# Keys by way of DRAM and attention two heads at a time, in an eight-core sequence block on Trainium2

## The chip, the cores and the metric

The kernel runs on the 8 NeuronCores of one Trainium2 chip, every core with the same program and its own share of the tokens; nothing is exchanged between cores. The metric is the device time in microseconds (us) of the slowest core.

## The reference

Four conditioned blocks follow one another on x of shape (2, 1024, 256), with a condition vector of 64 numbers for each of the two sequences. The third block has the attention that is changed here (16 heads of 16 channels, all 1024 tokens as keys):

```python
x = _L0(x, cond)   # RMS norm, 256 -> 2*1024, GELU gate, int8 activations, ternary 1024 -> 256, residual
x = _L1(x, cond)   # adapter 256 -> 128 -> 256, whose weights are generated from cond, residual
# L2
q, k, v = split(a @ W_q.T), split(a @ W_k.T), split(a @ W_v.T)     # a = gamma * rmsnorm(x) + beta
attn = softmax(scale * einsum('bnqd,bnkd->bnqk', q, k))
x = x + alpha * (einsum('bnqk,bnkd->bnqd', attn, v) reshaped) @ W_o.T
x = x + alpha2 * swiglu(gamma2 * rmsnorm(x) + beta2)
x = _L3(x, cond)   # layer norm, tanh(cond) added, scale and bias
```

## The kernel before

A core owns 256 query tokens (2 tiles of 128) of one sequence and computes L0, L1 and the keys and values of L2 for all 1024 tokens of it (8 tiles). All is in float32; products that need its precision split each operand into a rounded high part and a low remainder (the names end in H and L) and add three passes, high-high, low-high and high-low (`passes`).

The tokens go through the adapter and the projections in three parts, `SUBS = ((0, 4), (4, 2), (6, 2))`: tiles 0 to 3, 4 and 5, 6 and 7. Each engine runs its own list of steps in a fixed order, written out by hand; semaphores join the lists. PSUM has 8 banks of 512 float32 columns.

For the scores each head has a slot of 64 rows, `SLOT`. Rows 0 to 47 hold three copies of its 16 channels (for keys high, high, low; for queries high, low, high), so that one matmul of 64 rows forms the three-pass product. In rows from 48 on the keys hold 1 and then 0, and the queries the negated row maximum and then 0, so that the second score product already has the maximum taken off. Two heads (j = 0, 1) share the 128 partitions of `KS[P, PAIRS, S]` and `QS[P, PAIRS, OWN]`: 8 pairs.

- `project(n)` makes K and V of one token tile in a bank (tokens on partitions), or Q of the two own tiles. `projected(n)` on ScalarE and `projected_low(n)` on VectorE place them in `KT`, `QT` (128 tokens x 16 heads x 64) and `VS`.
- `turn(n)` on TensorE transposes `KT` and `QT` into the layout above, four 128x128 transposes to a bank: 4 turns for Q, 16 for K, by `TURNS`. ScalarE or VectorE copies the bank to `QS` or `KS` (`turned`).
- Units by `attention_plan`: "M" forms 512 columns of scores of one head (queries on partitions) and VectorE takes their negated maxima (`NM2`); `negate(p)` reduces them over the keys into `QT`; "T" turns a pair of `QT` with the maxima in it again into `QS`; "O" and "W" turn the attention's output. A pair of heads has 8 units M. Before the exponentials begin, pairs 0 and 1 have all their maxima (16 units) and pairs 2 and 3 those of the first 512 keys (8 units); the other 40 units lie beside the exponentials.
- The exponentials are 64 steps (4 groups of 4 heads, 4 pieces of 256 keys, 4 heads): a score product of 512 columns in one of four banks, an exponential on ScalarE from PSUM to `PT`, and after four of them `weigh`, 16 matmuls with V into bank 7.
- SyncE issues every DMA, in one order. In the first 30 us these are loads with 128 partitions as destination, but for two: a first piece of `smallSB`, and the rest of it, `smallSB[:, D:]`, 64 partitions of 7 KB each, behind x, xT, the four pieces of `RAW` and `downRaw` (4.2 MB together) and ahead of the pieces of `ring`. After the projections it waits for `proj_mm` 7 and then loads `woRaw`, `ghRaw` (four pieces) and `ooRaw`, the weights of what follows. GpSimd splits them after the last turn (`turn_mm`).

```python
EXP_BANKS = (4, 5, 6, 3)
def unit_bank(n):
    return 3 - n % 2 if n < BESIDE else (n + 1) % 3
```

## Time and profile before

| | us |
|---|---|
| median of 3 runs (231.69 to 244.33) | 236.43 |
| the profiled execution | 233.3 |
| its span on the slowest core (core 3) | 231.5 |
| spans of the eight cores | 221.4 to 231.5 |
| core 3: TensorE busy / VectorE / ScalarE / GpSimd | 200.6 / 141.5 / 106.9 / 59.4 |
| DMA, core 3 | 28.42 MB |

A span runs from a core's first instruction to its last; the profiled execution took 1.8 us more than its longest span. Times in the rows below count from the start of core 3's span. In that span L0 lasts to about 116 us, the projections and turns to 154.7, the exponentials to 199.6, and the output projection, the SwiGLU and L3 to the end.

### The profile page before, as it was taken

What the parts mean: (1) busy time and instruction counts of PE and PEld (TensorE: products, weight loads), DVE (VectorE), ACT (ScalarE), POOL (GpSimd) and SP (SyncE); (2) the same over time, 40 slices, a digit from 0 to 9 for tenths busy, and PEclk for the clock granted to TensorE, in tenths of its full rate; (3) what the DMA queues carried; (4) which work ended last, traced back from release to release, by engine and by line L of the source; (5) the groups of instructions that cost most, each with busy time, mean ns of one, the idle gap of its engine ahead of it and who ended that gap; (6) DMA issues with size and microseconds to landing.
All of it is one profiled execution on the core that took longest, in us unless ns stands there. A gap on an engine that the chain in (4) does not pass through costs nothing.

```text
span 231.5 us, 3871 instructions; the slowest of 8 cores (221.4 to 231.5 us)
## 1 busy us (share of the span) xinstructions
PE 200.6 (87%) x1529; PEld 144.5 (62%) x1529; DVE 141.5 (61%) x265; ACT 106.9 (46%) x217; POOL 59.4 (26%) x60
## 2 busy tenths in 40 slices
PE   4844599999999997798499998999999997989990
PEld 4722478667766764586388666666565644559990
DVE  2622399339629392799836778678988821046554
ACT  2141721233222231346447765668868798622110
POOL 1002000002101040834340341029999500010003
PEclk9987599799999999999979999999999999999999
DMA  4999998559679999000000089000000000000001
GB/s 120 260 221 248 380 367 283 193 185 284 212 217 277 316 327 357 7 0 0 0 3 0 1 215 353 25 0 0 3 1 3 0 3 0 3 0 0 3 0 45
DMA packets 7937, 28.42 MB, mean 123 GB/s; under 512 B 1008, under 2 KB 2480, under 8 KB 5616
## 3 DMA queue, kind: packets, MB, share of 16 engines
q1 hardware_dynamic: 7920, 28.19, 39.4%
q8 instruction: 12, 0.20, 0.3%
q14 instruction: 5, 0.04, 0.1%
HBM read 27.92 MB, written 0.26 MB: 122 GB/s over the span
## 4 chain that ended last, share of the span: by engine, by line
PE 60%; DVE 13%; DMA 12%; ACT 7%; issue 4%; SPq 2%; POOL 1%; POOLq 0%; DVEq 0%; ACTq 0%
PE PS L1019 14%; DMA RAW<-in_upT 8%; PE PS L980 8%; PE PS L1184 6%; PE PS L1231 6%; PE PS L1386 5%; PE PS L1038 5%; PE PS L1152 3%; DMA ring<-in_genT 3%; DVE NM L906 3%; ACT PT L659 3%; PE PS L1342 3%; PE PS L1060 3%; DVE XN L779 1%; DVE HID L823 1%
## 5 line engine op out<-in xcount | busy, mean ns | idle before, releaser
L906 DVE TENSOR_REDUCE NM<-PS 128x1 f32<-128x512 f32 (+1 forms) x64 | 41.4, 686 | 9.8 <-PE PS L1184 9.7
L659 ACT ACTIVATE PT<-PS 128x512 f32<-128x512 f32 x64 | 33.8, 617 | 5.0 <-PE PS L1342 4.7
L1019 PE MATMUL PS<-upH,HH 128*128 128x512 f32 x64 | 22.9, 440 | 9.7 <-ACT HID L559 5.1
L559 ACT ACTIVATE HID<-PS,st 128x512 f32<-128x512 f32 x16 | 10.9, 685 | 33.2 <-PE PS L1019 26.5
L1184 PE MATMUL PS<-KS,QS 64*128 64x256 f32 (+1 forms) x96 | 24.3, 365 | 1.7 <-DVE NM L906 1.1
L383 POOL TENSOR_SCALAR st<-st 128x4 f32<-128x4 f32 (+2 forms) x8 | 1.5, 192 | 86.6 <-ACT junk L475 29.4
L813 DVE SCALAR_TENSOR_TENSOR HID<-PS,st,HID 128x512 f32<-128x512 f32 x16 | 12.0, 747 | 17.7 <-PE PS L1019 17.6
L1019 PE MATMUL PS<-upH,HL 128*128 128x512 f32 x64 | 21.1, 413 | 0.0
L1019 PEld LDWEIGHTS PS<-upH,HH 128*128 128x128 f32 x64 | 11.7, 204 | 15.0 <-ACT upH L551 8.9
L1019 PE MATMUL PS<-upL,HH 128*128 128x512 f32 x64 | 20.8, 407 | 0.0
L1184 PEld LDWEIGHTS PS<-KS,QS 64*128 64x128 f32 x96 | 13.3, 184 | 10.1 <-issue 5.6
L1231 PE MATMUL PS<-PT,VS 128*32 128x256 f32 x256 | 17.1, 385 | 1.5 <-ACT OTS L647 1.1
L1038 PE MATMUL PS<-ring,cond 128*32 128x256 f32 x256 | 17.1, 398 | 1.2 <-DMA ring<-in_genT 1.2
L1342 PE MATMUL PS<-QS,KS 64*128 64x256 f32 x128 | 17.1, 311 | 0.9 <-ACT PT L659 0.9
L1019 PEld LDWEIGHTS PS<-upH,HL 128*128 128x128 f32 x64 | 12.9, 201 | 3.0
L1342 PEld LDWEIGHTS PS<-QS,KS 64*128 64x128 f32 x128 | 11.9, 185 | 4.5 <-ACT PT L659 2.5
L1019 PEld LDWEIGHTS PS<-upL,HH 128*128 128x128 f32 x64 | 12.4, 197 | 3.5 <-DVE upL L723 0.8
L566 ACT ACTIVATE QTS<-PS 128x1024 bf16<-128x1024 bf16 x8 | 8.2, 1023 | 11.1 <-PE PS L1050 11.1
L723 DVE TENSOR_TENSOR upL<-RAW,upH 128x1024 fp32r<-128x1024 f32 x4 | 4.9, 1226 | 11.9 <-ACT upH L551 11.9
L1038 PEld LDWEIGHTS PS<-ring,cond 128*32 128x32 f32 x256 | 7.3, 111 | 7.7 <-issue 2.3
L551 ACT ACTIVATE upH<-RAW 128x1024 fp32r<-128x1024 f32 x4 | 4.2, 1052 | 16.8 <-DMA RAW<-in_upT 16.8
L1231 PEld LDWEIGHTS PS<-PT,VS 128*32 128x32 f32 x256 | 6.8, 109 | 7.3 <-ACT PT L659 2.8
(195 smaller groups left out, 418.7 us busy)
## 6 DMA issues: line engine op xcount, KB each, us to landing
ring<-in_genT SPq DMA_DIRECT2D x16, 1024.0 KB, 7.8
RAW<-in_upT SPq DMA_DIRECT2D x4, 512.0 KB, 12.2
ghRaw<-in_ghT SPq DMA_DIRECT2D x4, 512.0 KB, 8.6
XTR<-in_xT SPq DMA_DIRECT2D x2, 512.0 KB, 13.2
X<-in_x SPq DMA_DIRECT2D x2, 512.0 KB, 16.7
downRaw<-in_downT SPq DMA_DIRECT2D x1, 1024.0 KB, 20.1
ooRaw<-in_outT SPq DMA_DIRECT2D x1, 1024.0 KB, 10.4
qkvRaw<-in_qkvT SPq DMA_DIRECT2D x1, 768.0 KB, 9.6
```

What stands on the lines that cost most here:

```text
L559: nc.scalar.activation(HID[:, t % 2, half * W:(half + 1) * W], PS[:, (2 * u) % 3, :], ACT.Gelu, scale=rs0[:, t:t + 1]).then_inc(gelu_made, 1)
L566: nc.scalar.activation(QTS[:, v % 2, :, :].rearrange("p f n -> p (f n)"), PSB[:, 0:FF], ACT.Copy).then_inc(qt_read, 1)
L659: nc.scalar.activation(PT[:, e % PTS, :], PS[:, EXP_BANKS[e % 4], :], ACT.Exp, scale=0.25).then_inc(exp_made, 1)
L813: nc.vector.scalar_tensor_tensor(h, PS[:, (2 * u + 1) % 3, :], rs0[:, t:t + 1], h, ALU.mult, ALU.mult).then_inc(hid_made, 1)
L906: nc.vector.tensor_reduce(dst, src, AX.X, ALU.max, negate=True).then_inc(s1_read[bank], 1)
L980: mm = nc.tensor.matmul(dst, stationary[a], moving[b_], start=(first and n == 0), stop=(last and n == 2))
L1019: mm = nc.tensor.matmul(PS[:, n % 3, :], (HH, HL)[a][c][:, k, cols], (upH, upL)[b_][:, k, w:w + W], start=(a, b_, k) == (0, 0, 0), stop=(b ...
L1038: mm = nc.tensor.matmul(PS[32 * j:32 * j + 32, 4 + d // PIECES, 0:D], cond2[:, 32 * e:32 * e + 32], ring[:, d % RING, first:first + D], st ...
L1184: mm = nc.tensor.matmul(PS[:, bank, cols], QS[rows, p, P * a:P * a + P], KS[rows, p, keys], start=True, stop=True)
L1231: mm = nc.tensor.matmul(PS[32 * h:32 * h + 32, 7, 0:OWN], VS[:, kt, 4 * g + h, :], PT[:, (4 * J + h) % PTS, OWN * kk:OWN * kk + OWN], star ...
L1342: mm = nc.tensor.matmul(PS[:, EXP_BANKS[(e + j) % 4], OWN * kk:OWN * kk + OWN], KS[rows, p, P * kt:P * kt + P], QS[rows, p, :], start=True ...
L1386: mm = nc.tensor.matmul(PS[:, 5 + f % 3, OWN * vg:OWN * vg + OWN], (ghH, ghL)[a][:, k, ws], (A5H, A5L)[b_][:, k, :], start=(a, b_, k) == ( ...
```

## The change

1. K is projected with channels on partitions: `PROJ` lists nine projections (K of tokens 0 to 511 in two, of 512 to 767 and 768 to 1023 in one each; V of two tiles each, four times; Q). Its high and low parts stand in `KH` and `KL` (128 channels x 2 x 1024 tokens). For each part u of the tokens SyncE writes both to a scratch tensor in DRAM and reads them back to `KS`: six DMAs with a destination of 16 partitions each. The 16 turns of K and their copies go. Rows from 48 of `KS` are set to 1 by four memsets of GpSimd (`key_ones`) ahead of everything; the zero rows of the queries cancel what is 1 below row 48.
2. A unit M has both heads of a pair: 1024 columns in two neighbouring banks and one maximum over them, 32 instead of 64. Ahead of the exponentials there are now 18 such units (pairs 0 and 1 whole, the first 512 keys of pairs 2 to 6), in two places in turn, banks 2-3 and 0-1; the 14 others lie beside the exponentials and all use banks 0-1.
3. An exponential takes both heads' 1024 columns, 32 instead of 64, in two places (banks 3-4 and 5-6). The units T turn two pairs at once, 4 instead of 8.
4. Order: on TensorE K of tokens 0 to 511 comes first, then V, Q and the rest; the wait for `k_in[0]` stands ahead of the first unit M, the waits for `k_in[1]` and `k_in[2]` ahead of the units that need these keys. The K projection of tokens 768 to 1023 comes after the first two units M. The weight loads on SyncE come after all of `scatter_keys` and wait for `proj_mm` 9. GpSimd no longer waits for `turn_mm`.

```diff
-PTS = 8
+PTS = 4
+PROJ = (("K", 0, 0, 0), ("K", 0, 1, 1), ("V", 0, 0, 5), ("Q", 0, 0, 7), ("V", 0, 2, 5),
+        ("K", 1, 0, 7), ("V", 1, 4, 5), ("K", 2, 0, 4), ("V", 2, 6, 6))
+TURNS = ((0, 0, 0), (2, 1, 1), (4, 0, 0), (6, 1, 1))
-EXP_BANKS = (4, 5, 6, 3)
+EXP_BANKS = (3, 5)
+PLACES = (2, 0)
 EARLY = 2
-AHEAD = 2
+AHEAD = 5
+    steps = [[m[2][:1], m[2][1:], m[3][:1], m[3][1:], [], turn[1:2], m[4][:1], []],
+             [m[4][1:], m[5][:1], m[5][1:], [("O", 0, 0, 0)], m[6][:1], turn[2:3], m[6][1:], m[7][:1]],
+             [m[7][1:2], m[7][2:3], m[7][3:], [("O", 1, 0, 0)], [], turn[3:], [], []],
+             [[], [("W", 0, 0, 0)], [], [("O", 2, 0, 0)], [], [], [], []]]
+def unit_place(n):
+    if n < BESIDE:
+        return n % 2
+    return int(KINDS[n] == "M")
...
-            sp.wait_ge(proj_mm, 7)
+            def scatter_keys(u):
+                first, n = SUBS[u]
+                tokens = slice(P * first, P * (first + n))
+                made = (2, 4, 5)[u]
+                for part, (src, sem_) in enumerate(((KH, high_made), (KL, low_made))):
+                    sp.wait_ge(sem_, made)
+                    sp.dma_start(kd[part, :, tokens].rearrange("(m c) t -> c m t", c=P),
+                                 src[:, :, tokens].bitcast(F32)).then_inc(k_out[part], 16)
+                sp.wait_ge(ks_ones, RING)
+                for part in range(2):
+                    sp.wait_ge(k_out[part], 16 * (u + 1))
+                    rows = kd[part, :, tokens].rearrange("(p j d) t -> j d p t", d=DH, j=2)
+                    for j in range(2):
+                        for r in ((0, 1), (2,))[part]:
+                            row = SLOT * j + DH * r
+                            sp.dma_start(KS[row:row + DH, :, tokens].bitcast(F32), rows[j]).then_inc(k_in[u], 16)
+            for u in range(NS):
+                scatter_keys(u)
+            sp.wait_ge(proj_mm, len(PROJ))
             sp.dma_start(woRaw[:, :, :], woT).then_inc(ld_wo, 16)
...
+            def key_ones(s):
+                gp.wait_ge(gen_mm, 2 * PIECES - RING + s + 1)
+                nc.gpsimd.memset(KS[:, 2 * s:2 * s + 2, :].bitcast(F32), 1.0).then_inc(ks_ones, 1)
...
-            gp.wait_ge(turn_mm, len(TURNS))
...
+                    nc.scalar.activation(PT[:, e % PTS, :], PS[:, bank:bank + 2, :].rearrange("p b n -> p (b n)"),
+                                         ACT.Exp, scale=0.25).then_inc(exp_made, 1)
...
+                if kind == "K":
+                    for c in ((m,) if u == 0 else range(KD)):
+                        dst = PS[:, bank, 0:width[u]] if u == 0 else PS[:, bank, width[u] * c:width[u] * (c + 1)]
+                        cs = slice(P * c, P * c + P)
+                        for k in range(KD):
+                            mm = passes(dst, (qkvH[:, k, cs], qkvL[:, k, cs]), (AH[u][:, k, :], AL[u][:, k, :]),
+                                        k == 0, k == KD - 1)
...
+            turned_stacks(len(TURNS) - 1)
+            pe.wait_ge(k_in[0], 96)
             units(first_units[:2])
             project(7)
             project(8)
+            units(first_units[2:])
+            units(ahead_units)
+            pe.wait_ge(k_in[1], 96)
+            units(second_units)
+            pe.wait_ge(k_in[2], 96)
+            units(last_units + before)
```

## Rows read from the trace of the kernel before

**Rows 1.** The page: busy time of each engine, share of the span, instructions.

```profile
PE 200.6 (87%) x1529; PEld 144.5 (62%) x1529; DVE 141.5 (61%) x265; ACT 106.9 (46%) x217; POOL 59.4 (26%) x60
```

**Rows 2.** Stages of core 3: from:to, length, busy time of five engines, clock, DMA share, GB/s.

```profile
116.30:154.70 38.40, 36.65 (x203) 26.71 (x201) 26.37 (x52) 24.48 (x54) 8.54 (x12) 0.97 0.29 90
154.70:199.60 44.90, 41.89 (x471) 25.25 (x470) 28.64 (x55) 37.61 (x76) 27.15 (x17) 1.00 0.01 2
199.60:231.50 31.90, 25.71 (x183) 22.87 (x183) 15.90 (x42) 5.96 (x18) 2.66 (x6) 1.00 0.03 9
```

**Rows 3.** Groups by form: busy us, mean ns of one, idle before.

```profile
L659 ACT ACTIVATE PT<-PS 128x512 f32<-128x512 f32 x64 | 33.8, 617 | 5.0 <-PE PS L1342 4.7
L906 DVE TENSOR_REDUCE NM<-PS 128x1 f32<-128x512 f32 x32 | 21.1, 687 | 6.1 <-PE PS L1184 6.1
L820 DVE TENSOR_REDUCE st<-HID 128x1 f32<-128x1024 f32 x8 | 9.8, 1219 | 0.2
L1152 PE MATMUL PS<-identF,KT 128*128 128x128 f32 x64 | 9.8, 281 | 0.0
L542 ACT ACTIVATE KS<-PS 128x512 fp32r<-128x512 f32 x15 | 8.7, 595 | 4.9 <-PE PS L1152 4.7
L566 ACT ACTIVATE QTS<-PS 128x1024 bf16<-128x1024 bf16 x8 | 8.2, 1023 | 11.1 <-PE PS L1050 11.1
```

**Rows 4.** Timelines of VectorE, ScalarE and TensorE: start us, us, what, how many.

```profile
161.90 1.88 DVE L906 TENSOR_REDUCE NM<-PS 128x1 f32<-128x512 f32 x3
194.45 4.03 ACT L659 ACTIVATE PT<-PS 128x512 f32<-128x512 f32 x8 [0.58 <-PE PS L1342]
132.40 0.51 PE L1184 MATMUL PS<-KS,QS 64*128 64x512 f32 x2
132.83 0.50 PE L980 MATMUL PS<-qkvH,AH 128*128 128x512 f32 x1
150.64 0.49 PE L1184 MATMUL PS<-KS,QS 64*128 64x512 f32 x1
151.06 0.66 PE L1152 MATMUL PS<-identF,KT 128*128 128x128 f32 x4
160.31 0.51 PE L1342 MATMUL PS<-QS,KS 64*128 64x256 f32 x4
160.65 0.41 PE L1184 MATMUL PS<-KS,QS 64*128 64x512 f32 x3
161.45 1.07 PE L1231 MATMUL PS<-PT,VS 128*32 128x256 f32 x16
```

**Rows 5.** The chain that ended last, in the projections: start us, us, what.

```profile
116.71 2.31 PE PS L980 x6
...
119.46 1.44 PE PS L980 x12
```

**Rows 6.** Stages as in Rows 2: clock at 115 us, and three stretches full of loads.

```profile
20.00:24.00 4.00, 0.71 (x4) 0.25 (x2) 0.00 (x0) 0.00 (x0) 0.00 (x0) 0.88 1.00 219
24.00:30.00 6.00, 4.22 (x10) 3.42 (x11) 3.07 (x4) 4.21 (x5) 0.00 (x0) 0.51 1.00 397
115.20:118.60 3.40, 3.40 (x13) 2.64 (x11) 1.71 (x4) 0.91 (x4) 0.91 (x2) 0.50 0.00 0
137.00:144.00 7.00, 6.25 (x36) 3.98 (x34) 5.43 (x9) 4.16 (x7) 2.44 (x3) 1.00 1.01 348
```

**Rows 7.** DMA issues: how many, KB each, median us to landing.

```profile
smallSB<-in_smallW SPq DMA_DIRECT2D x1, 448.0 KB, 20.0
woRaw<-in_woT SPq DMA_DIRECT2D x1, 256.0 KB, 4.2
out<-Y SPq DMA_DIRECT2D x2, 128.0 KB, 1.7
```

**Rows 8.** SyncE's timeline: the four issues of `ghRaw`.

```profile
132.43 3.44 SPq L359 DMA_DIRECT2D ghRaw<-in_ghT  x4
```

**Rows 9.** GpSimd's timeline at 103 us.

```profile
103.12 2.34 POOL L422 MEMSET VS<- 128x2048 f32 x1
```

More of the change, by code:

```diff
@@ L293, in build @@
         s1_mm = sem("s1_mm")
-        s1_read = [sem(f"s1_read{i}") for i in range(4)]
+        s1_read = [sem(f"s1_read{i}") for i in range(len(PLACES))]
         neg_made = sem("neg_made")
@@ L1134, in project @@
                 mm.then_inc(proj_mm, 1)
             def turn(n):
-                kind, first, p, pairs, bank, _ = TURNS[n]
-                if n == 0:
-                    pe.wait_ge(hid_made, 2 * NT)
-                    pe.wait_ge(low_made, Q_UNIT + 1)
-                if kind == "K":
-                    pe.wait_ge(low_made, {0: 5, 4: 7, 6: 9}[first])
-                earlier = [m for m in range(n) if TURNS[m][4] == bank]
+                p, bank, _ = TURNS[n]
+                pe.wait_ge(low_made, 3)
@@ L1144, in turn @@
+                earlier = [m for m in range(n) if TURNS[m][1] == bank]
                 if earlier:
-                    engine = TURNS[earlier[-1]][5]
+                    engine = TURNS[earlier[-1]][2]
                     pe.wait_ge(turn_read[engine], turn_reads(engine, earlier[-1]))
-                for a in range(pairs):
-                    for i in range(4 // pairs):
+                for a in range(2):
+                    for i in range(OT):
                         heads = slice(2 * (p + a), 2 * (p + a) + 2)
-                        src = QT[:, i, heads, :] if kind == "Q" else KT[:, (first + i) , heads, :]
-                        col = (W // pairs) * a + P * i
+                        col = OWN * a + P * i
@@ L1170, in units @@
             def units(us):
-                for kind, p, q, c, j in us:
+                for kind, p, q, c in us:
                     n = unit[0]
@@ L1176, in units @@
                         turned_at[kind, p] = n
-                    if bank_uses(n) >= 2:
-                        pe.wait_ge(s1_read[bank], bank_uses(n) - 1)
+                    if place_uses(n) >= 2:
+                        pe.wait_ge(s1_read[unit_place(n)], place_uses(n) - 1)
                     if kind == "M":
                         first, tiles = SUBS[c]
-                        rows, keys = slice(SLOT * j, SLOT * j + SLOT), slice(P * first, P * (first + tiles))
+                        keys = slice(P * first, P * (first + tiles))
@@ new lines, in units @@
+                        continue
+                    if kind == "T":
+                        pe.wait_ge(neg_made, 2 * p + 2)
+                        for a in range(2):
+                            for i in range(OT):
+                                src = QT[:, i, 4 * p + 2 * a:4 * p + 2 * a + 2, :].rearrange("p h e -> p (h e)").bitcast(F32)
+                                col = OWN * a + P * i
+                                mm = nc.tensor.transpose(PS[:, bank, col:col + P], src, identF[:, :])
@@ L1202, in residual @@
             def residual():
-                last = max(n for n in range(unit[0]) if unit_bank(n) == X2_BANK)
-                pe.wait_ge(s1_read[X2_BANK], bank_uses(last))
+                last = max(n for n in range(unit[0]) if unit_place(n) == 1)
+                pe.wait_ge(s1_read[1], place_uses(last))
                 nc.tensor.matmul(PS[:, X2_BANK, :], identF[:, :], X[:, 0:OT, :].rearrange("p a d -> p (a d)"),
@@ L1304, in _ @@
-            units(first_units[6:])
-            turn(6)
-            turned_stacks(3)
-            units(second_units[:2])
-            turn(7)
-            turn(8)
-            units(second_units[2:])
-            turn(9)
-            turned_stacks(7)
-            units(last_units[:2])
-            turn(10)
-            turn(11)
-            units(last_units[2:])
-            turn(12)
-            units(ahead_units[:2])
-            turn(13)
-            units(before)
-            for n in range(14, 20):
-                turn(n)
-                units(ahead_units[n - 12:n - 11])
@@ L1367, in _ @@
             pe.wait_ge(xb5_made, 1)
-            for n in range(unit[0] - 3, unit[0]):
-                pe.wait_ge(s1_read[unit_bank(n)], bank_uses(n))
+            pe.wait_ge(s1_read[0], place_uses(unit[0] - 1))
             for i in range(OT):
```

357 lines of the change are left out of this document (158 added, 199 removed), and 4 rows, old and new, of the table TURNS.

## The prediction

> **What bounds the kernel now.** I read the page's busy times first: no engine is idle enough to be free, TensorE leads with 87% [rows 1]. Then the stages, since an average over stages says little [rows 2]. From 116.3 to 154.7 us, projections and turns, TensorE is busy 36.7 of 38.4 us; from 154.7 to 199.6, the exponentials, 41.9 of 44.9, with ScalarE at 37.6 and VectorE at 28.6 behind it. Only these two stages, 83.3 us, are touched; 31.9 us of tail follow unchanged [rows 2]. The groups by form then give durations [rows 3], and the timelines give what a further instruction costs where they follow one another without a gap [rows 4]. The DMA share is 0.29 and 0.01 in the two stages [rows 2], so a transfer looks free there; whether it is depends on how soon its data are wanted, and this is where the prediction is decided.
>
> **Prices.** VectorE: three maxima over 512 columns take 1.88 us, one alone 0.69, so each further one takes 0.60 [rows 3, 4]. 512 more columns cost 1.219 - 0.687 = 0.53 [rows 3], so a maximum over 1024 takes 1.22, and 1.13 in a row. ScalarE: eight exponentials in 4.03 us, one alone 0.62, so 0.49 each [rows 3, 4]; 1024 columns take 1.02 alone [rows 3] and, with 0.43 more for 512 columns, 0.92 in a row. TensorE: two units M of 512 columns, one for each head, take 0.43 us (132.40 to 132.83), and one unit alone ahead of a transpose takes 0.42 (150.64 to 151.06) [rows 4]: the two heads' products run side by side when they are neighbours. The same holds for the score products: four of 256 columns take 0.34 us when more products of 64 rows follow (160.31 to 160.65) [rows 4], and I take 0.43 when `weigh` follows. `weigh` costs 1.0 (1.07 less the overlap of its end) [rows 4].
>
> **What goes.** 16 turns of K: 64 transposes, 9.8 us of TensorE, and 16 copies, 15 of them of ScalarE at 0.6 [rows 3]. These stand on the path: TensorE is the bound of that stage. VectorE saves 32 x (1.20 - 1.13) = 2 us and ScalarE 32 x (0.98 - 0.92) = 2 us. The K and V projections stay the same columns: 8 x 6 x 512 before; 12 x 512 + 24 x 256 for K and 48 x 256 for V after. No gain or loss.
>
> **What comes, up to the first unit M.** The first K projection starts at 116.7 at half clock (0.50 granted) and takes 2.31 us [rows 5, 6]; the second has the same columns as the twelve products of Q, 1.44 [rows 5]. So K of tokens 0 to 511 is there at 120.5, and its high half in `KH` at 121.1 (a copy of 0.6 [rows 3]). SyncE issues the write, 3.44 / 4 = 0.86 [rows 8]. It lands after some 4 us: 128 KB stored take 1.7, 256 KB loaded take 4.2 [rows 7], and this is 512 KB; I take 126, bounds 124.5 and 127.5. The low half runs 1 us behind.
>
> Then six reads with 16 partitions each bring 96 rows x 8 pairs x 512 tokens x 4 bytes = 1.57 MB. Their rate is the disputed price. Loads with 128 partitions run at 348 and 397 GB/s [rows 6]. But from 20 to 24 us the DMA engines are just as full (share 1.00) and move only 219 [rows 6]. What sits there is by my inference the load of `smallSB`, the only large one with 64 partitions: it stands behind 4.2 MB in the queue, is issued at 9 us and lands 20.0 later [rows 7]. So half the partitions gave about half the rate. For 16 partitions the nearest row gives one bound, no further fall, 219 GB/s and 7.2 us (or 397 and 4.0, if that stretch was slow for another reason); proportion gives the other, 55 GB/s and 28.6 us. I take the geometric middle, 110 GB/s: 14.3 us. With 1 us for the first byte, `k_in[0]` is complete at **141.5**.
>
> The Trainium skill speaks here against the change: "SBUF — State Buffer", section "Door 1: The DMA port swizzle (why `[64,N]` ≈ `[32,N]`)", says that a DMA's rate follows how many of 16 ports its partitions reach, 328 GB/s for 128 partitions, 196 for 64 and 104 for 16 at 1 MiB each; and "Can I just issue two DMAs to hit both halves?" says that two such DMAs hardly add. By that page the reads would take 15.1 us, an estimate; the trace agrees at 64 partitions (219) and shows nothing at 16.
>
> What hides it? TensorE has the second K, V, Q, the adapter's rest, K of tokens 512 to 767 and four turns of Q. Walking the four lists from 120.5: V, Q and V (3 x 1.44) with the adapter's products and a turn reach 126.2; the adapter's last part and the halves it needs 128.1; K of tokens 512 to 767 129.6; its copy, then the squares of the last two tiles, which now stand behind that copy, 131.3; GpSimd's rstd 132.6; `normed(2)` and the copy of turn 1 on VectorE 134.0; turn 3 and its copy 135.3. This is an estimate (products at the prices above, small steps at 0.3 to 1.1), against 132.4 for the first unit before [rows 4]. So 26 us of issue, landing and rate stand against 14.8 us of cover (120.5 to 135.3), and TensorE is idle for 6 us. It then starts at half clock, as it did at 115.2 after a pause [rows 6].
>
> **From the first unit M to the first exponential.** VectorE is now the bound: TensorE needs 0.43 a unit (0.86 at half clock) against 1.13. Unit 0: products 141.5 to 142.4, maximum to 143.6. Then stands `input_halves(2)` in VectorE's list, 1.4, to 145.0, on which K of tokens 768 to 1023 waits; that and V take 2.9 + 1.4 us of TensorE, to 149.3. The 16 units left run from 149.9: 15 x 1.13 + 1.22 = 18.2, to 168.1. Negating 0.4, the turn T 0.7, its copy 0.6: the first score product of the exponentials is at **169.9**, against 154.7 before [rows 2]: **+15.2**. (VectorE had done 24 of 64 units by then; now it has done 36 of 64.) The later transfers are hidden in this picture: 0.79 MB each, 7.2 us; the second's write is queued in the DMA engines behind the first's reads, lands near 143.5 and is complete at 152.5, wanted at 163; the third follows the K projection, written by 153.5, complete at 162.5, wanted at 165.5, thin cover of 3 us. At 55 GB/s both would be late, +7 more.
>
> SyncE's queue: the weight loads move from 132.4 [rows 8] to about 157. Their 3.3 MB at 348 GB/s [rows 6] end near 173, GpSimd's splits of them (27 us of busy time [rows 2]) near 190, wanted from 200 on: nothing. The four memsets, 2.34 each [rows 9], fall between the last pieces of the generator and the split of the projection weights, which they may push by up to 0.6 us; the K projection starts 15 us later. I price them at nothing.
>
> **The exponentials.** Per piece of 256 keys (two steps now, four before) TensorE needs 0.34 + 0.43 + 1.0 = 1.77, ScalarE 1.83; with the hand-over I take 1.95. Each unit M adds 0.43, T 0.5, O and W 0.37. The plan's 16 pieces then give 9.2, 10.5, 9.5 and 8.3 for the four groups, 37.5. But units M have one place here: from one to the next TensorE must leave 0.43 + 1.22 + 0.1 = 1.75 us, and where one stands in an odd step and the next in the following even step (four times) only 0.8 pass: 4 x 0.95 = 3.8. That stall is priced from nothing (if ScalarE's lag covers it) to 3.8; I take 3.8, as VectorE's 1.22 is sure. With 1.1 for the last `weigh`: 42.4, against 44.9 [rows 2]: **-2.5**.
>
> **Sum.** 233.3 + 15.2 - 2.5 = **246.0 us**, 5.4% over the profiled execution, whose own time is 1.3% under the median of 236.4; against that median it would be 4% more. The sum is in the profiled execution's terms. A change under 2% can't be told from none here.
>
> **Rivals.** (1) The round trip is hidden: the reads run at 219 GB/s or more, `k_in[0]` is there at 134.3. Then VectorE still must do 18 units and 1.4 us ahead of the exponentials: first score product at 161.8, +7.1, less 2.5: 237.9. For it: only one stretch shows the low rate. Against: that stretch was full. (2) Not slower: as (1), and the stall for the single place isn't there, because VectorE's 14 units fall in the time in which TensorE waits for ScalarE anyway, so the exponentials take 37.5 + 1.1 and not 42.4: 7.1 - 6.3 = +0.8, 234; if the maxima also run without the gap at `input_halves`, 232. It decides where the reads exceed 1.57 MB in 8.3 us, 190 GB/s. The full load of the path by 18 x 1.13 us of VectorE is why I see no way to gain 2%. (3) Reads in proportion to partitions, 55 GB/s: first unit at 156, 260; with the third transfer late, 267.
>
> **How the numbers follow.** Forecast 0.68, its own range 241 to 251 (a rate of 85 to 150 GB/s is -4 to +4 us, the stall -4 to 0, landing +-1.5); rival 1 0.14, rival 2 0.08, rival 3 0.10. The range takes in rival 1 and half the way to rival 3, 237 to 256. Slower by over 2%, above 238: the forecast, rival 3 and half of rival 1, 0.85. Within 2%: the other half and nearly half of rival 2, 0.11. Faster 0.04.
>
> **What would show it.** In the profile after: each KS read with 16 partitions landing about 2.4 us after the one before; a stretch with a DMA share near 1 at about 110 GB/s; TensorE idle ahead of the first unit M, released by a DMA, for about 6 us, with the clock at 0.50 behind it; maxima of 1024 columns at 1.22 us, 18 in a row with hardly a gap; exponentials of 1.02. I am wrong if the first unit M isn't released by the DMA, if the later `k_in` also hold TensorE, or if the exponentials' stage is far from 42 us.

## The result and the profile after

The changed kernel takes **249.6 us** (median of nine runs, 247.8 to 252.1), the kernel before 236.3 beside it (ten runs); the ratio is **1.072**, with a 95% interval of 1.065 to 1.079. The forecast was 246.0, range 237 to 256, slower: the sign and the path of K held, the term of the exponentials did not. Medians are over all executions, while a ratio compares only those of both kernels in which no group of four cores ran slower at a lowered clock; `no_trip` had one such execution, and so has no ratio.

Where the time went, as a table. P0 is the start of the first K projection, M the first unit M, E the first score product of the exponentials, W the start of the last product of the last `weigh`. Each number is the median over the eight cores of one profiled execution, read from the first and last starts of these instructions; the rows of the experiments are told further down.

| kernel | P0 | P0 to M | P0 to E | E to W | W to the end | median span |
|---|---|---|---|---|---|---|
| before | 114.2 | 16.0 | 38.4 | 44.5 | 32.3 | 230.4 |
| after | 114.4 | 23.3 | 52.8 | 44.8 | 32.3 | 245.6 |
| no_trip | 114.9 | 19.4 | 49.1 | 45.0 | 32.2 | 239.2 |
| wide_reads | 112.1 | 19.2 | 48.1 | 44.7 | 32.3 | 236.8 |
| direct | 113.1 | 19.6 | 49.9 | 45.1 | 32.3 | 238.7 |
| warm | 113.3 | 24.4 | 53.0 | 45.3 | 32.3 | 243.1 |
| ahead3 | 113.3 | 22.9 | 48.1 | 51.2 | 32.3 | 243.9 |
| ahead6 | 113.0 | 23.0 | 54.8 | 41.8 | 32.3 | 241.7 |
| halves | 112.3 | 22.9 | 52.4 | 44.3 | 32.3 | 239.8 |
| warm_all | 112.8 | 24.3 | 52.7 | 43.4 | 32.3 | 240.7 |
| best | 113.2 | 24.0 | 54.6 | 39.9 | 32.3 | 239.1 |
| exp_pairs | 112.4 | 15.8 | 38.2 | 45.8 | 32.3 | 229.3 |
| exp_pairs2 | 113.6 | 15.8 | 38.3 | 43.2 | 32.3 | 227.7 |
| pairs_warm | 112.6 | 16.8 | 39.2 | 43.2 | 32.3 | 227.2 |

P0 moves by some us from one execution to the next with the arrival of the first loads, so the stages are compared and not the spans. The kernels in which nothing of the exponentials was changed against after (no_trip, wide_reads, direct, warm) have 44.7 to 45.3 from E to W, so a difference of 0.3 us there is no finding. The change costs 14.4 us between P0 and E and saves nothing in the exponentials (+0.3); ahead and behind it nothing moved.

The rows of after are those of core 1, the slowest. Its page: busy times, and from the 40 slices the granted clock and the DMA's rate.

```profile
PE 197.2 (80%) x1501; PEld 143.1 (58%) x1501; DVE 141.9 (57%) x230; ACT 93.2 (38%) x156; POOL 64.1 (26%) x60
PEclk9975589999999999997999557555599999999997
GB/s 132 192 226 244 294 355 297 208 267 241 268 226 320 302 377 23 0 0 0 71 181 122 145 120 167 239 356 4 0 3 0 3 0 3 1 3 0 0 3 44
```

TensorE and ScalarE have less to do than before (200.6 and 106.9 [rows 1]) and the kernel is slower: the work that went is not what it waits for now. Seven slices in a row, in which K comes back and the maxima run, have the clock at 5 to 7; three slices in a row in which K comes back move only 122, 145 and 120 GB/s.

The same stages as in [rows 2], and shorter stretches of them: from:to, length, busy times (and counts) of TensorE, its weight loads, VectorE, ScalarE and GpSimd, clock, DMA share, GB/s.

```profile
118.20:170.70 52.50, 35.15 (x185) 25.96 (x184) 32.60 (x44) 12.87 (x27) 13.73 (x14) 0.70 0.77 166
170.70:216.00 45.30, 39.03 (x457) 23.37 (x458) 20.09 (x27) 35.05 (x40) 20.84 (x14) 0.90 0.00 1
...
130.00:136.00 6.00, 4.03 (x33) 3.82 (x33) 2.72 (x4) 2.96 (x8) 2.21 (x4) 0.96 1.07 121
136.00:140.80 4.80, 1.30 (x7) 0.90 (x5) 0.69 (x1) 1.02 (x2) 0.00 (x0) 0.50 1.06 166
...
152.50:162.00 9.50, 6.80 (x18) 2.59 (x18) 9.50 (x9) 0.00 (x0) 0.91 (x1) 0.50 1.08 229
...
170.70:179.80 9.10, 7.29 (x56) 5.16 (x56) 4.38 (x5) 4.10 (x5) 8.94 (x6) 0.50 0.00 0
179.80:190.00 10.20, 9.09 (x122) 5.53 (x120) 6.52 (x10) 8.47 (x10) 9.91 (x7) 1.00 0.01 2
```

The first line answers to the first of [rows 2]: 52.5 us instead of 38.4, TensorE busy 35.2 of them. From 130 to 136 us the DMA engines are full (1.07) at 121 GB/s, a third of the 348 and 397 of [rows 6]. From 152.5 to 162 VectorE is busy 9.50 of 9.50 us: the new bound. And the clock is at half (1.2 of 2.4 GHz) from 152.5 to 179.8 (0.50 from 162 to 170.7 too), nine us into the exponentials.

The chain that ended last, from P0 to E: start us, us, what.

```profile
118.24 2.90 PE PS L997 x12
...
121.17 0.61 ACT KH L557
121.79 4.23 DMA k_channels<-KH
...
128.36 12.45 DMA KS<-k_channels
...
140.95 0.81 PE PS L1207 x2
141.78 1.23 DVE NM L928
...
144.38 5.21 PE PS L997 x24
149.59 0.47 PE PS L1207 x2
150.09 17.07 DVE NM L928 x15
...
168.84 1.10 PE PS L1218 x4
...
170.70 0.80 PE PS L1350 x4
```

This is the forecast's walk nearly line by line: write, reads, first unit M, the gap of `input_halves(2)`, the projections of the last keys, and sixteen maxima with no gap. TensorE's own timeline has 3.65 us of idle time ahead of the first unit M, released by the reads:

```profile
140.95 1.22 PE L1207 MATMUL PS<-KS,QS 64*128 64x512 f32 x4 [3.65 <-DMA KS<-k_channels]
```

Prices, from the groups by form (busy us, mean ns of one, idle before) and from the DMA issues (how many, KB each, median us to landing):

```profile
L684 ACT ACTIVATE PT<-PS 128x1024 f32<-128x1024 f32 x32 | 31.3, 1028 | 10.3 <-PE PS L1350 10.0
L928 DVE TENSOR_REDUCE NM<-PS 128x4 f32<-128x1024 f32 x16 | 19.4, 1223 | 12.8 <-PE PS L1207 12.8
L928 DVE TENSOR_REDUCE NM<-PS 128x2 f32<-128x1024 f32 x16 | 18.6, 1218 | 7.1 <-PE PS L1207 7.1
```

```profile
KS<-k_channels SPq DMA_DIRECT2D x6, 256.0 KB, 8.6
KS<-k_channels SPq DMA_DIRECT2D x12, 128.0 KB, 4.5
...
k_channels<-KH SPq DMA_DIRECT2D x1, 512.0 KB, 4.2
```

In the exponentials the chain has two kinds of pieces that the forecast did not have in this number: `weigh` (L1259) at half clock, and maxima (L928) on which TensorE waits.

```profile
176.61 1.86 PE PS L1259 x16
...
180.01 1.00 PE PS L1259 x16
...
192.74 1.24 DVE NM L928
...
194.02 0.54 PE PS L1207 x2
194.59 1.24 DVE NM L928
...
195.87 0.55 PE PS L1207 x2
196.44 1.24 DVE NM L928
```

There are seven such maxima in this stage's chain, the four from 192.74 on in a row, 1.85 us from one to the next.

### The profile page after: what moved, and what is told of

The parts are those of the page before. It is cut to its first block, busy times and chain, and to the rows that moved or that the text cites. A ratio compares the mean times of both kernels' runs of the same rounds, so it can differ in the third digit from the quotient of the medians.

```text
span 247.8 us, 3723 instructions; the slowest of 8 cores (239.3 to 247.8 us)
## 1 busy us (share of the span) xinstructions
PE 197.2 (80%) x1501; PEld 143.1 (58%) x1501; DVE 141.9 (57%) x230; ACT 93.2 (38%) x156; POOL 64.1 (26%) x60
## 4 chain that ended last, share of the span: by engine, by line
PE 49%; DVE 19%; DMA 18%; ACT 6%; issue 3%; SPq 2%; POOL 1%; POOLq 0%; DVEq 0%; ACTq 0%
PE PS L1036 13%; DVE NM L928 11%; DMA RAW<-in_upT 9%; PE PS L997 7%; DMA KS<-k_channels 5%; PE PS L1259 5%; PE PS L1391 5%; PE PS L1055 4%; PE PS L1350 3%; PE PS L1207 3%; DMA ring<-in_genT 3%; PE PS L1077 2%; ACT PT L684 2%; DMA k_channels<-KH 2%; ACT QTS L597 1%
## 5 line engine op out<-in xcount | busy, mean ns | idle before, releaser
L928 DVE TENSOR_REDUCE NM<-PS 128x2 f32<-128x1024 f32 (+1 forms) x32 | 37.9, 1220 | 19.8 <-PE PS L1207 19.8
L684 ACT ACTIVATE PT<-PS 128x1024 f32<-128x1024 f32 x32 | 31.3, 1028 | 10.3 <-PE PS L1350 10.0
L1036 PE MATMUL PS<-upH,HH 128*128 128x512 f32 x64 | 22.9, 441 | 12.0 <-ACT upH L582 8.9
L1207 PE MATMUL PS<-KS,QS 64*128 64x256 f32 (+1 forms) x96 | 20.5, 489 | 14.8 <-DVE NM L928 10.9
L423 POOL TENSOR_SCALAR st<-st 128x4 f32<-128x4 f32 (+2 forms) x8 | 1.5, 192 | 96.1 <-ACT junk L513 29.5
L1207 PEld LDWEIGHTS PS<-KS,QS 64*128 64x128 f32 x96 | 10.5, 250 | 24.8 <-DVE NM L928 18.3
L1036 PE MATMUL PS<-upL,HH 128*128 128x512 f32 x64 | 21.5, 420 | 0.0
L1259 PE MATMUL PS<-PT,VS 128*32 128x256 f32 x256 | 18.0, 401 | 0.5 <-ACT PT L684 0.5
L1055 PE MATMUL PS<-ring,cond 128*32 128x256 f32 x256 | 16.3, 384 | 0.9 <-DMA ring<-in_genT 0.9
L1350 PE MATMUL PS<-QS,KS 64*128 64x256 f32 x128 | 15.1, 328 | 1.2 <-ACT QS L668 0.8
L1036 PEld LDWEIGHTS PS<-upL,HH 128*128 128x128 f32 x64 | 13.0, 205 | 3.6 <-DVE upL L749 0.7
L1350 PEld LDWEIGHTS PS<-QS,KS 64*128 64x128 f32 x128 | 11.0, 211 | 4.9 <-issue 2.7
L597 ACT ACTIVATE QTS<-PS 128x1024 bf16<-128x1024 bf16 x8 | 8.2, 1023 | 11.2 <-PE PS L1067 11.2
L1259 PEld LDWEIGHTS PS<-PT,VS 128*32 128x32 f32 x256 | 6.9, 112 | 6.1 <-ACT PT L684 0.9
```

The lines of the kernel that those rows point to most:

```text
L597: nc.scalar.activation(QTS[:, v % 2, :, :].rearrange("p f n -> p (f n)"), PSB[:, 0:FF], ACT.Copy).then_inc(qt_read, 1)
L684: nc.scalar.activation(PT[:, e % PTS, :], PS[:, bank:bank + 2, :].rearrange("p b n -> p (b n)"), ACT.Exp, scale=0.25).then_inc(exp_made, 1)
L928: nc.vector.tensor_reduce(dst, src, AX.X, ALU.max, negate=True).then_inc(s1_read[place], 1)
L1036: mm = nc.tensor.matmul(PS[:, n % 3, :], (HH, HL)[a][c][:, k, cols], (upH, upL)[b_][:, k, w:w + W], start=(a, b_, k) == (0, 0, 0), stop=(b ...
L1055: mm = nc.tensor.matmul(PS[32 * j:32 * j + 32, 4 + d // PIECES, 0:D], cond2[:, 32 * e:32 * e + 32], ring[:, d % RING, first:first + D], st ...
L1207: mm = nc.tensor.matmul(PS[:, bank + j, cols], QS[rows, p, P * a:P * a + P], KS[rows, p, keys], start=True, stop=True)
```

## The experiments

Two questions were open: what sets the arrival of K, and why the exponentials did not get 2.5 us shorter. In all that follows P0, M, E, W are those of the table.

**no_trip: no transfer at all.**

```diff
-            for u in range(NS):
-                scatter_keys(u)
...
-            pe.wait_ge(k_in[0], 96)
+            pe.wait_ge(ks_ones, RING)
+            pe.wait_ge(low_made, 4)
```

> Leaves out the DRAM round trip: no write and no read of the keys, KS keeps the ones of its memsets, TensorE waits only for these. Times are counted from the first K projection (P0); in the changed kernel the first unit M is at P0 + 23.0 us and the first score product of the exponentials at P0 + 52.8, and the ratio to before is 1.072. Theory (the 16-partition reads hold up the first unit M, and the pause halves the clock for the K and V projections behind it): first unit at P0 + 19, exponentials at P0 + 46 to 47, ratio 1.042 to 1.048. Rival A (what costs is VectorE's 18 maxima ahead of the exponentials, the transfer is nearly hidden): exponentials at P0 + 51, ratio above 1.06. Rival B (the whole loss is the transfer): ratio 1.00 to 1.01.

Measured: 245.3 us median of four (241.3 to 248.2), beside 235.4 for the kernel before; only the stages are used. M comes at P0 + 19.4 instead of 23.3, E at 49.1 instead of 52.8, between the 46 to 47 of the theory and the 51 of rival A. The trip costs 3.7 us, and 10.7 of the 14.4 stay without it. So what hides the trip is 19.4 us long, not 18.6 as forecast, and the larger part of the loss is the order of the work and VectorE, as in rival 1. That rival put E at P0 + 45.1 (161.8 less 116.7), 4 too early. The cores tell most of it: two of them (3 and 5) do reach E at 46.1 and 46.2, the others at 47.6 to 49.9. On core 3 the granted clock did not fall between the first unit M and the 24 products that stand behind the first two maxima (1.00), on core 0 it did (0.51); the chains of the two, core 3 first:

```profile
137.26 3.13 PE PS L976 x24
```

```profile
136.45 4.41 PE PS L976 x24
```

On core 4 these products take 5.49 us. The same shows in the next two kernels: where they take 3.13 or 3.14 (cores 0 and 6 of wide_reads, core 7 of direct), M to E is 27.4 us and E comes at P0 + 46.1, where they take 5.49 (core 1 of wide_reads, core 0 of direct) M to E is 30.3 and E comes at 50.0. At full clock rival 1 would have cost 7.7 us, near its 7.1.

**wide_reads: the same bytes out of DRAM, landing in all 128 partitions.** The exponentials' scale is 0.0001 here, the rest is as in the changed kernel.

```diff
-                            sp.dma_start(KS[row:row + DH, :, tokens].bitcast(F32), rows[j]).then_inc(k_in[u], 16)
...
+                    for pair in ((0, 1, 2, 3), (4, 5))[part]:
+                        m = P * (pair % 2)
+                        sp.dma_start(KS[:, pair, tokens].bitcast(F32),
+                                     kd[part, m:m + P, tokens]).then_inc(k_in[u], 16)
```

> The same writes, and six reads of the same 256 KB and 128 KB behind the same semaphores, but each with 128 partitions as destination (a pair's whole column block) instead of 16. The keys are then in the wrong places, so the scores are meaningless; the exponentials take a scale of 0.0001 to stay finite. Theory (the rate follows the partitions of the destination): the reads end within 5 to 6 us of the first, ahead of TensorE's arrival, so first unit at P0 + 19, as without any transfer, ratio 1.042 to 1.048. Rival C (the rate is set by the small pieces of the scratch tensor's rows, by the write's landing or by eight cores reading DRAM at once): first unit stays at P0 + 22 to 23, ratio 1.065 to 1.075.

Measured: ratio 1.048 (1.033 to 1.062), 245.5 us; M at P0 + 19.2, E at 48.1: as with no transfer, and what its theory had. The reads of 256 KB now land 4.3 us after their issue instead of 8.6:

```profile
KS<-k_channels SPq DMA_DIRECT2D x6, 256.0 KB, 4.3
```

Same bytes, same queue, same write ahead of them: what is slow is the landing in 16 partitions. The trip as such fits into what hides it.

**direct: into 16 partitions, but not by way of DRAM.** The rows of W_k are put into the order (head of the pair, channel, pair), so that `KH[:, j]` holds for each channel the eight pairs in a row, and a sixteenth of `KS` is one transfer.

```diff
-                    sp.dma_start(kd[part, :, tokens].rearrange("(m c) t -> c m t", c=P),
-                                 src[:, :, tokens].bitcast(F32)).then_inc(k_out[part], 16)
...
+                for j in range(2):
+                    made = (1 + j, 4, 5)[u]
+                    for src, sem_, places in ((KH, high_made, (0, 1)), (KL, low_made, (2,))):
+                        sp.wait_ge(sem_, made)
+                        for r in places:
+                            row = SLOT * j + DH * r
+                            sp.dma_start(KS[row:row + DH, :, tokens].bitcast(F32),
+                                         src[:, j, tokens].bitcast(F32)).then_inc(k_in[u], 16)
```

> The transfer without the stay in DRAM: K's channels come out of the projection in the order head of the pair, channel, pair, so that each sixteenth of KS can be filled straight from KH or KL, again by transfers that end in 16 partitions, 1.57 MB for the first chunk. Theory (the rate into 16 partitions is 115 to 121 GB/s wherever the data come from; what the trip adds is the write of 4.2 us and the wait for it): the first transfers start at P0 + 3 us (P0: start of the first K projection) instead of P0 + 14, take 12.5 to 14 us, and are complete at P0 + 17 to 18, before TensorE is ready (P0 + 19.2, as with no transfer at all). So the first unit M comes at P0 + 19.2 to 20, the first score product of the exponentials at P0 + 48 to 49.5, the ratio is 1.04 to 1.05. Rival (a transfer between two places of the same memory pays at both ends, or small pieces of 2 KB from 128 partitions are slow as sources): complete at P0 + 23 or later, ratio 1.065 to 1.09.

Measured: ratio 1.039 (1.008 to 1.071), 244.8 us; M at P0 + 19.6, E at 49.9. The rate is the same as out of DRAM; two stretches of core 4, TensorE at full clock in both, columns as above:

```profile
124.00:128.00 4.00, 2.99 (x23) 2.58 (x22) 3.14 (x8) 2.01 (x5) 0.00 (x0) 1.00 1.08 121
128.00:132.00 4.00, 4.00 (x35) 3.78 (x33) 1.01 (x3) 2.26 (x7) 1.12 (x3) 1.00 1.08 120
```

So 120 GB/s is the price of 16 partitions wherever the data come from; what helped is the start at P0 + 3 instead of P0 + 8. This gives back 3.8 us up to M and 2.9 up to E, of a change that is otherwise whole.

**warm: products of no use in TensorE's pauses,** 16 ahead of the first unit M and two behind each later one, up to the last ahead of the exponentials.

```diff
+            pe.wait_ge(low_made, 4)
+            fill(16)
             pe.wait_ge(k_in[0], 96)
...
+                    units([one])
+                    fill(2)
```

> The changed kernel with products nobody reads: 16 of 512 columns ahead of the wait for the first keys, and two after each unit M that precedes the exponentials, all into a free bank, so that TensorE is never idle there. Theory (half clock costs twice: about 2.3 us in the K and V projections behind the first units, and some 2 us at the head of the exponentials, where my sum had gone by full clock): granted clock 1.00 from 135 us on, first unit unchanged at P0 + 23, exponentials at P0 + 50.5, their stage 42 to 43 us instead of 44.8, ratio 1.050 to 1.058. Rival A (VectorE bounds the stretch, the clock is hidden behind it): exponentials at P0 + 52.5, stage 44.5, ratio 1.068 to 1.072.

Measured: ratio 1.065 (1.056 to 1.074), 248.5 us; the mean clock of the cores, 0.87 to 0.91 in the changed kernel, is 0.93 to 0.95 here, but E stays at 53.0 and the exponentials take 45.3, near rival A. Two things cancel ahead of E. M to E is 28.4 us instead of 29.5. But M itself comes 1.0 us later: on cores 3 and 7 the chain reaches it through the sixteen fillers (5.28 and 3.91 us) and not through the reads. The fifteen maxima in a row take 17.07 us with the fillers as without: with VectorE busy without a gap, TensorE's clock does not matter there. The 24 products behind the first maxima have no filler ahead of them and still take 4.30 to 4.62 us, so this run says nothing of what full clock would be worth there. And the clock fell again behind the last of the fillers, in the wait for the turn of Q; the chain of core 3 in the first steps of the exponentials has `weigh` (L1263) at half clock as before:

```profile
169.25 1.86 PE PS L1263 x16
```

**warm_all: the same, and six products ahead of that turn, three behind it, two or three in each of the first three steps.**

```diff
+            fill(6)
             units(before)
+            fill(3)
...
+                    if e < 3:
+                        fill((2, 3, 3)[e])
                     units(steps[g][s])
```

> As warm (products of no use in TensorE's pauses from the first unit M on), and now also in the pauses behind which the clock fell there: 6 ahead of the first turn of Q (TensorE waits 1.96 us for the last maxima), 3 behind it, and 2 or 3 before the units M of the first three steps. Theory (the exponentials' stage misses my 42 us by half clock in its first 10 us: in the changed kernel the score products there take 0.80 instead of 0.43, a weigh 1.86 instead of 1.0, 2.9 us together on core 3; warm left that stretch at half clock, so its 45.3 says nothing against it): the stage falls to 42 to 42.8 us, first score product of the exponentials unchanged at P0 + 52.5 to 53, ratio 1.05 to 1.06. Rival (TensorE waits there for the single place of the maxima, whatever its clock): the stage stays at 44.5 or more, ratio 1.065 to 1.075.

Measured: ratio 1.055 (1.050 to 1.060), 246.8 us; the exponentials take 43.4 us, 1.4 less than in the changed kernel and 1.9 less than with warm. That is between the two expectations, 42.8 and 44.5. The chain of core 3: `weigh` (L1263) is back at 1.00, and the maxima (L928), 1.85 us apart, are what remains.

```profile
171.65 1.24 DVE NM L928
...
172.93 0.55 PE PS L1211 x4
173.50 1.24 DVE NM L928
...
178.47 1.00 PE PS L1263 x16
```

**halves: each unit M beside the exponentials is reduced bank by bank.**

```diff
+                            for j in range(2):
+                                dve.wait_ge(s1_mm, unit_signals(n) - 1 + j)
...
+                                nc.vector.tensor_reduce(*one, AX.X, ALU.max, negate=True).then_inc(
+                                    s1_read[place] if j else half_read, 1)
```

On TensorE the product into each of the two banks waits for the maximum of that bank alone.

> Beside the exponentials each unit M is reduced one bank at a time (two maxima over 512 columns, each freeing its own bank), everything else as in the changed kernel. Theory (the stage of the exponentials is 44.8 us and not 42 because TensorE stands still for the single pair of banks: 0.55 us of products, 1.24 of maximum, 1.85 a unit where units follow one another): the wait shrinks to the 0.69 of one half, the stage falls to 41 to 42.5 us, the ratio to 1.055 to 1.062. Rival (TensorE's own work, busy 39 of 44 us, and the half clock at its beginning set the stage): 44 us or more, ratio 1.067 to 1.077.

Measured: ratio 1.055 (1.042 to 1.068), 247.1 us, but by the stages only 0.5 us of it is in the exponentials (44.3), little more than the kernels differ there anyway. My theory of the wait for the place was too narrow. The chain of core 3 (L937 is the maximum of one bank, L1225 its product):

```profile
177.62 1.28 DVE NM L937 x2
...
178.94 0.38 PE PS L1225
```

Two maxima in a row take 1.28, as one over both banks takes 1.24, and TensorE still waits for both, as the score products stand behind the second bank's product in its list.

**ahead3 and ahead6: how many units M lie ahead of the exponentials.** `AHEAD` is 5 in the changed kernel, with 14 units beside; here 3 with 18 beside, and 6 with 12.

```diff
-AHEAD = 5
+AHEAD = 3
```

> AHEAD 3 instead of 5: 14 units M ahead of the exponentials instead of 18, 18 beside them instead of 14, everything else as in the changed kernel. By my prices: 4 x 1.13 = 4.5 us less ahead, 4 x 0.43 = 1.7 and two or three more stalls of 0.95 beside the exponentials, so exponentials at P0 + 48.3, their stage 48.5 to 49.5, ratio 1.060 to 1.070. Rival (a unit beside the exponentials costs nothing): stage unchanged at 44.8, ratio 1.053. Rival (each pays the whole wait for its one place, 1.75 us): stage 51 to 52, ratio 1.08.

> Two more units M (those of pair 7, first chunk) ahead of the exponentials and two fewer beside them, the opposite dose to AHEAD = 3. With units ahead at 1.18 us each and those beside at the 1.6 us that four more of them cost there: first score product of the exponentials at P0 + 55.1, stage 41 to 41.8 us, sum -0.8 us, ratio 1.064 to 1.072. If the last units beside are cheaper than the average (a wait that ScalarE's lag covers), stage 43 us or more, sum +0.5 to +2, ratio 1.074 to 1.08.

Measured: ahead3 has a ratio of 1.079 (1.070 to 1.089), ahead6 of 1.066 (1.053 to 1.079). From 3 to 5, E moves by 4.7 us and the exponentials by -6.4; from 5 to 6, by 2.0 and -3.0. So ahead3 came out as the second of its rivals (51 to 52) and ahead6 as expected. A unit M costs 1.0 to 1.2 us ahead of the exponentials and 1.5 to 1.6 beside them. The forecast had 1.13 and, with all its stalls, 0.43 + 3.8 / 14 = 0.70.

**exp_pairs and exp_pairs2: the exponentials' half of the change alone,** in the kernel before, K's path and the maxima untouched.

```diff
-EXP_BANKS = (4, 5, 6, 3)
+EXP_BANKS = (5, 6, 3, 4)
...
-                    act.wait_ge(s2_mm, e + 1)
...
+                    if s % 2 == 0:
+                        act.wait_ge(s2_mm, e + 2)
...
+                        nc.scalar.activation(PT[:, place:place + 2, :].rearrange("p a n -> p (a n)"),
+                                             PS[:, bank:bank + 2, :].rearrange("p b n -> p (b n)"),
+                                             ACT.Exp, scale=0.25).then_inc(exp_made, 2)
```

> The other half of the change by itself: the kernel before, K path and maxima untouched, only its exponentials take two banks at a time (1024 columns, 32 instead of 64). ScalarE's work falls from 64 x 0.617 / 0.49 to 32 x 1.02 / 0.92, 2 to 3 us less. If ScalarE's turn is what TensorE waits for in places (ScalarE holds 16% of the chain in that stage), the stage falls from 44.5 to 42.5 to 44 us, ratio 0.99 to 0.997. Rival (an exponential can start only when both heads' products are there and frees both banks at once, so the hand-over is coarser): 45 to 47 us, ratio 1.003 to 1.012.

Measured: ratio 1.008 (1.004 to 1.013), under 2%; the exponentials take 45.8 us, 1.3 more than before, as the rival had it. ScalarE's timeline on core 3 shows the copy of a group's sum, `OTS`, behind the third pair of the next group, where TensorE waits for it:

```profile
164.40 1.03 ACT L661 ACTIVATE PT<-PS 128x1024 f32<-128x1024 f32 x1
165.32 0.38 ACT L647 ACTIVATE OTS<-PS 128x256 f32<-128x256 f32 x1
```

exp_pairs2 has it one pair earlier:

```diff
-                    if s == 4 and g >= 1:
+                    if s == 2 and g >= 1:
```

> As exp_pairs, with the copy of a group's sum behind the second instead of the third pair of exponentials of the next group, where ScalarE had it behind its fifth single one. In exp_pairs the chain shows TensorE waiting 0.8 to 1.0 us for that copy in each of three groups. Theory (the loss of 1.3 us in the stage is this order and not the pairing): stage 43.5 to 44.5 us, ratio 0.993 to 1.0. Rival (the coarser hand-over itself costs): stage 45.3 or more, ratio 1.003 to 1.01.

Measured: ratio **0.993** (0.988 to 0.999), 234.3 us beside 234.0; the exponentials take 43.2 us. By the time this is no change, as it is under 2%; the stage shows the gain. The loss was the order and not the pairing. Pairing is worth 1.3 us there, with one copy in the right place; three copies in the wrong place cost 2.6.

**best: direct, ahead6, halves and warm_all together.**

> The changed kernel with everything that the runs found dear taken out at once: transfers straight from KH and KL (direct), two more units M ahead (ahead6), maxima beside the exponentials by banks (halves), TensorE kept at work in its pauses (warm_all). If the parts add: first score product at P0 + 51 to 52 (direct 49.9, ahead6 +2.1, halves none), stage 44.8 - 3.0 - 0.5 - 2.4 = 38.9, sum 90.4 against 97.5 of the changed kernel and 82.9 of the kernel before; ratio 1.025 to 1.04. So what is left would be VectorE's 20 maxima one behind another ahead of the exponentials, where the kernel before needs 24 half as long ones beside TensorE's turns. If they overlap (a clock that is high anyway, a stall that moves), ratio 1.04 to 1.055.

Measured: ratio 1.054 (1.047 to 1.062), 245.0 us. The exponentials take 39.9 us (38.9 expected), but E is at P0 + 54.6 instead of 51 to 52. The chain of core 4 has this ahead of the first unit M:

```profile
129.08 4.60 PE PS L1194 x16
```

These are the sixteen fillers ahead of the first unit M. With direct the keys are there by then, and nothing is left to fill: the fillers themselves stand on the path, and M comes at P0 + 24.0 instead of 19.6. Without them E would be at P0 + 50 to 52 and the ratio 1.035 to 1.045, by calculation from these 4.6 us and from the 51 to 52 expected; that was not run.

**pairs_warm: the pause ahead of the K projection filled.** exp_pairs2, and eleven products in TensorE's pause of 3 us ahead of the last `turn_quantised`.

```diff
+            pe.wait_ge(hid_made, 2 * NT - 1)
+            for _ in range(11):
+                nc.tensor.matmul(PS[:, 2, :], upH[:, 0, 0:P], upH[:, 0, 0:W], start=True, stop=True)
             turn_quantised(NT - 1)
```

> A kernel that may beat both: exp_pairs2 (the kernel before with paired exponentials, stage 43.2 us against 44.5) and eleven products of no use (0.22 us each at full clock) in TensorE's pause of 3.1 us ahead of the last turn of the quantised tile, which all cores have at 107 to 113 us and behind which their clock stands at 0.50 for 3 to 4 us, into the first K projection. Theory (half clock costs what it shows wherever TensorE is the bound): about 3.5 us at half clock become 1.8, so the whole kernel is 1.5 to 1.8 us shorter than exp_pairs2, ratio 0.984 to 0.989. Rival (what follows the pause waits for VectorE, ScalarE or GpSimd, not for TensorE, or the clock falls a little later instead): gain under 0.5 us, ratio 0.991 to 0.996.

Measured: ratio **0.993** (0.987 to 0.998), 232.8 us beside 234.5. That is no change by the 2%, with an interval that ends just below 1, and no better than exp_pairs2: the rival's forecast (0.991 to 0.996). P0 is a little earlier, and M and E follow 1.0 and 0.9 us later behind it. The clock was won. The stretch behind the pause, first in exp_pairs2 on core 0, then in pairs_warm on core 1:

```profile
110.00:112.00 2.00, 2.00 (x9) 1.78 (x10) 0.58 (x2) 0.90 (x1) 0.00 (x0) 0.50 0.00 0
```

```profile
112.00:114.00 2.00, 1.84 (x17) 1.43 (x15) 1.25 (x3) 1.02 (x1) 0.00 (x0) 1.00 0.00 0
116.00:118.00 2.00, 1.65 (x15) 1.44 (x12) 1.76 (x2) 1.50 (x4) 1.90 (x4) 1.00 0.04 8
```

But TensorE now has pauses behind it (1.65 of 2 us), and the chain of core 1 runs through VectorE instead:

```profile
116.24 2.60 DVE XN L783 x2
```

On this core the bound went from TensorE to VectorE in the same microseconds, and nothing was left of the 1.5 to 1.8 us expected.

## Why the prediction was right, and which terms it missed

The forecast counts from 116.7, where the chain has the first K projection; the table's P0, the start of its first product, lies 0.35 us earlier, so a difference of that size behind P0 is no finding.

- **K at 121.1 and its write landed at 126.** On core 1 the write goes off 3.6 us behind the start of the K projection in the chain (118.24) and lands 7.8 us behind it; forecast 4.4 and 9.3. Held.
- **Six reads at 110 GB/s, the disputed price.** 121 GB/s in the trace, 12.45 us for the last of them in the chain against 14.3 + 1. The first unit M comes 23.3 us behind P0 instead of 24.8. Held, and no_trip, wide_reads and direct show the cause: the 16 partitions of the destination. The size was partly luck: from the rows came only 55 and 219 GB/s as bounds, and nothing in them put the rate at their geometric middle. The Trainium skill ("SBUF — State Buffer", section "Door 1: The DMA port swizzle (why `[64,N]` ≈ `[32,N]`)") has 104 GB/s for 16 partitions at 1 MiB, and says that such a transfer reaches four of 16 ports; this case shows 119 to 121 GB/s (after and direct), a little more. Its section "Can I just issue two DMAs to hit both halves?" says that two transfers, at partitions 0 and 64, gain only 6% over one. This case agrees: in direct three transfers for either half of the partitions are in the queue together, and the rate stays 120.
- **TensorE's cover.** Forecast to P0 + 18.6, measured 19.2 to 19.6 where the keys were early. The prediction's "26 us of issue, landing and rate" is a slip: from 120.5 to 141.5 are 21, and only with 21 against 14.8 of cover do its 6 us of idle time come out. TensorE's pause was 3.65 us, the net cost of the transfers 3.7 to 4.7 us to E.
- **From M to E.** Forecast 28.4 us, measured 29.5: VectorE has 18 maxima of 1.14 to 1.24 with no gap but the one at `input_halves(2)`. In that gap the projections of the last keys take 4.4 to 5.2 us instead of 4.3. Held. The later `k_in` hold nobody. Together P0 to E is **+14.4** against +15.2.
- **Rival 1's price** (the trip hidden: +7.1) was too low: +9.7 to 11.5 in three kernels. It had TensorE at full clock behind the first unit M, and most cores were not: the 24 products took up to 5.5 us instead of 3.1, and M to E up to 30.3 instead of 27.4. On the cores that kept the clock it is +7.7.
- **The exponentials, -2.5: missed.** They take 0.3 us more than before, 45.2 us with the last product against 42.4 forecast; a stage far from 42 us was among the prediction's own signs of being wrong. Two parts of this term failed. The full clock assumed for the whole stage is the first: core 1 stands at 0.50 until 179.8, nine us into it, because TensorE pauses in VectorE's long row of maxima; warm_all removes this and 1.4 us (1.9 against warm). The second is the price of the units M beside: 0.70 us each forecast, 1.5 to 1.6 measured at the margin. The forecast counted four waits of 0.95; the chain of core 1 has seven of 1.3. I had let TensorE go on with the other work of a step while VectorE reduces. But that work stands in TensorE's list behind the next unit's product, and so waits as well; halves shows that a finer release of the banks doesn't change it (0.5 us).
- **What stays open.** warm_all still takes 1.4 us more than the 42.0 us that the forecast has from E to W. Fourteen units at the price at the margin would make it some 12 us more, so either the first units beside cost much less than the last, or the pieces without units M were priced too high; this wasn't measured.
- **The sum.** In stages +14.7 against +12.7. The spans' medians differ by 15.2, the ratio of 1.072 stands for 17 us with an interval of 1.6 to either side; against the profiled 233.3 us the forecast's 246.0 was a ratio of 1.054. So the forecast was low by one part in sixty, 4 us. Two of these are the exponentials' term less what P0 to E came out better; the other two are in no stage of the table and stay unassigned.

## What to carry to other kernels

Price a transfer by the partitions in which it lands, and lay the data out so that it lands in all of them, or starts as early as its first piece exists; a full DMA share with a low rate beside it is the sign. A wider instruction saves its fixed part and takes away a place: where the narrow ones ran in three banks and the wide one has one, ask what stands behind the next product in the list of the engine that waits. And one half of a change can be good where the whole isn't: exp_pairs2 keeps the wide exponentials and the old path of K, and with it 1.3 us in that stage, though too little to show clearly in the time.

## What the runs showed of the hardware that was not expected

- A transfer between two places of SBUF runs at the same 120 GB/s into 16 partitions as one out of DRAM (direct, after).
- The clock differs from core to core for the same program and pause: in no_trip 24 products took 3.13 us on core 3, 4.41 on core 0 and 5.49 on core 4, and E differs by up to 3.8 us between cores. A median over cores hides it.
- Filling a pause kept the granted clock at 1.00 in the stretch right behind it (0.50 without, in the stretches shown); the next pause that was not filled brought it down again (warm). It paid only where TensorE was the bound behind it: 1.4 us in the exponentials, nothing at the K projection, and up to 4.6 us lost where the pause wasn't there any more (best).
- VectorE slows down beside GpSimd. On core 1 of the changed kernel the same `HID` line takes 0.75 us where GpSimd has only a small instruction beside it (`st`, 128x4) and 1.75 with GpSimd's `AL` split beside it; the `QB` line behind it takes 0.70 and, beside the second `AL` split, 1.67:

```profile
103.10 0.75 DVE L846 TENSOR_SCALAR HID<-HID,st 128x1024 f32<-128x1024 f32 x1
103.89 0.70 DVE L849 TENSOR_SCALAR QB<-HID 128x1024 bf16<-128x1024 f32 x1
...
110.62 1.75 DVE L846 TENSOR_SCALAR HID<-HID,st 128x1024 f32<-128x1024 f32 x1
112.40 1.67 DVE L849 TENSOR_SCALAR QB<-HID 128x1024 bf16<-128x1024 f32 x1
```

  The Trainium skill ("SBUF — State Buffer", section "Who interferes with whom") says that the two engines share a pair of ports, which some of VectorE's instructions use, `tensor_scalar` among them, and that whichever engine issues first then has the pair for its whole instruction while the other waits. The slow case agrees: the 1.0 us more is near the 1.26 of GpSimd's instruction, which had started 0.06 us earlier. The fast one does not fit as well, since the small instruction beside it has 1.03 us in the trace, had started 0.08 us earlier and cost nothing that shows:

```profile
110.56 1.26 POOL L470 TENSOR_TENSOR AL<-A,AH 128x512 fp32r<-128x512 f32 x1 [2.95 <-ACT AH L548]
```

  Together the two lines lose 2.0 us, of the 3.09 that TensorE then waits for `QB` a little ahead of the K projection. What the clock behind that pause would be without them was not run.
